# One distance product from bands of coordinates, and odd and even sums taken from PSUM by VectorE

### Which function is being tuned?

```python
# layer 0: attention, 8 heads of 16
scores = einsum('bhid,bhjd->bhij', q, k) / math.sqrt(HD) + edge_bias
scores = where(adj_mask[:, None], scores, -inf)
out = einsum('bhij,bhjd->bhid', softmax(scores), v)   # then @ W_o.T
# layer 1: convolution, messages by distance, gated unit
h = relu(_bn(_conv1d(xc, conv1_w, 0)))
h = _bn(_conv1d(h, conv2_w, 8))                       # 17 taps
x_conv = relu(h + xc)
s = x @ w_se.T + b_se                                 # 3 coordinates
sq = sum(s * s, axis=-1)
dist = sq[:, :, None] + sq[:, None, :] - 2.0 * einsum('bnd,bmd->bnm', s, s)
A = exp(-dist) * mask
msg = relu(x @ w_msg.T + b_msg)
x_nmp = einsum('bnm,bmd->bnd', A, msg)
gi = concat([x_conv, x_nmp]) @ w_ih.T + b_ih; gh = x @ w_hh.T + b_hh
r = sigmoid(gi_r + gh_r); z = sigmoid(gi_z + gh_z)
nn_ = tanh(gi_n + r * gh_n)
return (1.0 - z) * nn_ + z * x
```

### What does the change do?

- The coordinates of the four matrices become four bands of 32 partitions of one 128x128 tile, by four float32 products of 32 weight columns. Eight copies of the three coordinates stand in each band.
- ScalarE makes a scaled copy of it, and VectorE makes from both the operands U (128x128) and V (128x512, zero outside of each matrix's own band), by nine operations. V is no longer copied by DMA.
- The distances of all four matrices are one fp32r product of 512 columns. Its exponential is written over it in PSUM, later in ScalarE's order, and VectorE multiplies from there.
- VectorE takes the odd and the even sums from PSUM in four operations; ScalarE's copy of the odd sums goes.
- On TensorE the coordinates' product stands behind the scores of matrix 3, the distances behind flip(2), and ghn ahead of the weighted sums. pair_taps(3, 6) stands ahead of flip(3) instead of behind it; the scores of the next group follow flip(3); the spread and the message product (nmp) come behind weigh(3).
- On ScalarE c_hi stands behind the exponentials of the next group's matrix 0; on VectorE the maximum of these scores stands ahead of aT, and y and n_lo are later. GpSimd takes the first layer's rstd behind the second's.
- At the set-up the weight blocks are 36 instead of 37, in 9 batches instead of 10, and about 15 small VectorE operations make the columns that pick rows.

```diff
-        odd = sb("odd", [P, G, HALF + 2])
-        odd_sub = sb("odd_sub", [P, G, HALF])
         odd_res = sb("odd_res", [P, G, HALF])
-        U = sb("U", [P, G, P])
-        V = sb("V", [P, G, P])
+        kind = sb("kind", [P, 6])
+        pick = sb("pick", [P, 7])
+        coord_scaled = sb("coord_scaled", [P, P])
+        coord_hi = sb("coord_hi", [P, P], F32R)
+        U = sb("U", [P, P], F32R)
+        V = sb("V", [P, G, P], F32R)
         msg = sb("msg", [P, G, P])
...
-        ps_adjT, ps_s3, ps_v = bank[4], bank[4], bank[5]
+        ps_adjT, ps_v = bank[4], bank[5]
+        ps_coord, ps_u, ps_v_side, ps_s3 = (bank[7][:, i * P:(i + 1) * P] for i in range(4))
...
-                if has(t - 1):
-
-                    groups(sp, u_made, t - 1)
-                    sp.dma_start(V[0:3, :, :], U[0:3, :, :]).then_inc(v_rows, 16)
-                    sp.dma_start(V[64:67, :, :], U[32:35, :, :]).then_inc(v_rows, 16)
...
                 if has(l):
-                    groups(act, s_full, l)
-                    groups(act, dist_full, l - 1)
-                    count(act, v_rows, 32 * l)
-                    for row, f in ((0, ACT.Identity), (32, ACT.Square)):
-                        last = nc.scalar.activation(U[row:row + 3, :, :].rearrange("p b n -> p (b n)"),
-                                                    ps_s3[row:row + 3, :], f, bias=se_bias[row:row + 3, :])
-                    last.then_inc(u_made, 1)
-                if has(l):
...
                 if has(l):
-                    groups(act, odd_full, l)
-                    groups(act, odd_added, l - 1)
-                    nc.scalar.activation(odd[:, :, :], ps_odd, ACT.Copy).then_inc(odd_made, 1)
+                    groups(act, s_full, l)
+                    groups(act, coord_split, l - 1)
+                    nc.scalar.activation(coord_scaled[:, :], ps_s3, ACT.Identity, bias=pick[:, 6:7], scale=pick[:, 4:5]
+                                         ).then_inc(coord_made, 1)
                 copy_probT(0)
                 if opening:
                     high_qk(0, p)
                     high_qk(1, p)
                 exp(t, 2)
-                if has(l):
-                    groups(act, dist_full, l)
-                    groups(act, AT_made, l - 1)
-                    nc.scalar.activation(near[:, :], ps_dist, ACT.Exp, scale=2.0).then_inc(near_made, 1)
                 copy_probT(1)
                 exp(t, 3)
                 copy_probT(2)
                 if has(l):
-                    groups(act, nmp_full, l)
-                    groups(act, gin_full, l - 1)
-                    nc.scalar.activation(n_hi[:, :], ps_nmp, ACT.Copy).then_inc(n_hi_made, 1)
+                    groups(act, dist_full, l)
+                    groups(act, AT_made, l - 1)
+                    nc.scalar.activation(ps_dist, ps_dist, ACT.Exp, scale=2.0).then_inc(near_made, 1)
+                copy_probT(3)
                 if has(t):
...
-                copy_probT(3)
+                if has(l):
+                    groups(act, ghn_full, l)
+                    groups(act, rg_made, l - 1)
+                    nc.scalar.activation(ghn[:, :], ps_ghn, ACT.Identity,
+                                         bias=vec[:, V_HH + 2:V_HH + 3]).then_inc(ghn_made, 1)
                 if has(t):
                     groups(act, spread_full, t)
                     groups(act, wo_full, t - 1)
                     nc.scalar.activation(aT[:, :], ps_spread, ACT.Copy).then_inc(spread_made, 1)
                 if has(l):
-                    groups(act, ghn_full, l)
-                    groups(act, rg_made, l - 1)
-                    nc.scalar.activation(ghn[:, :], ps_ghn, ACT.Identity,
-                                         bias=vec[:, V_HH + 2:V_HH + 3]).then_inc(ghn_made, 1)
-                    groups(act, y_made, l)
+                    groups(act, nmp_full, l)
                     groups(act, gin_full, l - 1)
-                    nc.scalar.activation(c_hi[:, :], y[:, :], ACT.Relu).then_inc(c_hi_made, 1)
+                    nc.scalar.activation(n_hi[:, :], ps_nmp, ACT.Copy).then_inc(n_hi_made, 1)
...
                     exp(p, 0)
+                if has(l):
+                    groups(act, y_made, l)
+                    groups(act, gin_full, l - 1)
+                    nc.scalar.activation(c_hi[:, :], y[:, :], ACT.Relu).then_inc(c_hi_made, 1)
...
-                def even_columns():
+                def odd_sums():
+
+                    if has(l):
+                        groups(dve, odd_full, l)
+                        groups(dve, coord_made, l)
+                        groups(dve, res_made, l)
+                        groups(dve, c_lo_made, l - 1)
+                        groups(dve, c_hi_made, l - 1)
+                        V_.scalar_tensor_tensor(odd_res[:, :, :], ps_odd[:, :, 1:HALF + 1], minus_scale[:, :],
+                                                res_halves[:, :, :, 1], ALU.mult, ALU.add)
+                        V_.scalar_tensor_tensor(y_halves[:, :, :, 0], ps_odd[:, :, 0:HALF], scale12[:, 1:2],
+                                                res_halves[:, :, :, 0], ALU.mult, ALU.add).then_inc(odd_taken, 1)
+
+                def even_sums():
 
                     if has(l):
                         groups(dve, even_full, l)
-                        groups(dve, odd_made, l)
-                        V_.tensor_tensor(odd_sub[:, :, :], ps_even, odd[:, :, 1:HALF + 1], ALU.add)
-                        groups(dve, c_lo_made, l - 1)
-                        groups(dve, c_hi_made, l - 1)
-                        V_.tensor_tensor(y_halves[:, :, :, 0], ps_even, odd[:, :, 0:HALF], ALU.add
-                                         ).then_inc(odd_added, 1)
-                        groups(dve, odd_added, l)
-                        groups(dve, res_made, l)
-                        V_.scalar_tensor_tensor(odd_res[:, :, :], odd_sub[:, :, :], minus_scale[:, :],
-                                                res_halves[:, :, :, 1], ALU.mult, ALU.add).then_inc(odd_res_made, 1)
-                    denominator(t, 3)
-                    if has(l):
-                        V_.scalar_tensor_tensor(y_halves[:, :, :, 0], y_halves[:, :, :, 0], scale12[:, 1:2],
-                                                res_halves[:, :, :, 0], ALU.mult, ALU.add)
+                        groups(dve, odd_taken, l)
+                        V_.scalar_tensor_tensor(odd_res[:, :, :], ps_even, minus_scale[:, :], odd_res[:, :, :],
+                                                ALU.mult, ALU.add)
+                        V_.scalar_tensor_tensor(y_halves[:, :, :, 0], ps_even, scale12[:, 1:2], y_halves[:, :, :, 0],
+                                                ALU.mult, ALU.add).then_inc(odd_added, 1)
...
+                    odd_sums()
+                    if has(l):
+                        groups(dve, odd_taken, l)
+                        V_.scalar_tensor_tensor(ps_coord, ps_s3, se_bias[:, :], coord_scaled[:, :], ALU.add, ALU.mult)
+                        V_.scalar_tensor_tensor(coord_hi[:, :], ps_s3, se_bias[:, :], coord_scaled[:, :],
+                                                ALU.add, ALU.mult).then_inc(coord_split, 1)
+                        groups(dve, coord_split, l)
+                        V_.tensor_scalar(ps_u, ps_coord, kind[:, 1:2], pick[:, 2:3], ALU.mult, ALU.add)
+                        V_.tensor_scalar(ps_v_side, ps_coord, kind[:, 4:5], pick[:, 3:4], ALU.mult, ALU.add
+                                         ).then_inc(coord_picked, 1)
+                        groups(dve, coord_picked, l)
+                        groups(dve, dist_full, l - 1)
+                        V_.scalar_tensor_tensor(U[:, :], coord_hi[:, :].bitcast(F32), pick[:, 0:1], ps_u, ALU.mult, ALU.add)
+                        for b in range(G):
+                            rows = slice(BAND * b, BAND * b + BAND)
+                            last = V_.scalar_tensor_tensor(V[rows, b], coord_hi[rows, :].bitcast(F32), pick[rows, 1:2],
+                                                           ps_v_side[rows, :], ALU.mult, ALU.add)
+                        last.then_inc(uv_made, 1)
                     denominator(t, 2)
-                if has(l):
-                    groups(dve, near_made, l)
-                    groups(dve, adjT_made, l)
-                    V_.tensor_tensor(AT[:, :, :].rearrange("p b n -> p (b n)"),
-                                     AT[:, :, :].rearrange("p b n -> p (b n)"), near[:, :], ALU.mult
-                                     ).then_inc(AT_made, 1)
+                even_sums()
                 if has(t - 2):
...
-                even_columns()
-                if has(l):
-                    groups(dve, n_hi_made, l)
-                    groups(dve, gin_full, l - 1)
-                    V_.tensor_tensor(n_lo[:, :], ps_nmp, n_hi[:, :].bitcast(F32), ALU.subtract
-                                     ).then_inc(n_lo_made, 1)
+                denominator(t, 3)
+                if has(l):
```

(148 more changed lines are left out.)

31 lines of the change are left out of this document (14 added, 17 removed).

### What does the profiler show before the change?

The page is one execution under the profiler, slowest core; times in us unless marked ns, Lnnn a source line. Parts: engine busy times, 40 slices in busy tenths (PEclk is TensorE's granted clock), DMA queues, the critical chain, the costliest instruction groups (busy, mean ns, idle before and its releaser), DMA issues. The chain is left out here.

```text
span 622.7 us, 14938 instructions
## 1 busy us (share of the span) xinstructions
PE 566.6 (91%) x4922; PEld 505.7 (81%) x4922; DVE 459.2 (74%) x968; ACT 478.1 (77%) x1550; POOL 469.1 (75%) x338
## 2 busy tenths in 40 slices
PE   3564899999999999999999999999999999999995
PEld 2453888889898888888898888888898888888884
DVE  3683588787887878787887878787887878776444
ACT  2374696969787896969797897969697887959541
POOL 6948186978979696978979696978879696963150
PEclk9869699999999999999999999999999999999998
DMA  6919181826446281926345281917355371900000
GB/s 202 228 59 192 61 179 35 204 63 172 91 132 121 93 177 34 207 63 173 81 143 111 102 168 34 213 58 179 75 151 102 113 140 35 220 20 12 8 20 17
DMA packets 51532, 69.85 MB, mean 112 GB/s; under 512 B 4537, under 2 KB 38992, under 8 KB 47280
## 3 DMA queue, kind: packets, MB, share of 16 engines
q1 hardware_dynamic: 51504, 69.50, 46.1%
HBM read 48.32 MB, written 20.97 MB: 111 GB/s over the span
## 5 line engine op out<-in xcount | busy, mean ns | idle before, releaser
L539 ACT ACTIVATE prob<-prob,minus_max 128x128 f32<-128x128 f32 x512 | 198.2, 397 | 10.9 <-DVE minus_max L779 10.9
L418 POOL TENSOR_TENSOR prob<-prob,neg 128x1024 f32<-128x1024 f32 x64 | 157.9, 2467 | 5.0
L414 POOL TENSOR_TENSOR prob<-adj_t,we 128x1024 f32<-128x1024 f32 x64 | 124.0, 1938 | 14.1 <-PE ps_t L1096 9.4
L539 ACT ACTIVATION_READ_ACCUMULATOR prob<-prob,minus_max 128x1 f32 x512 | 100.2, 196 | 0.0
L779 DVE TENSOR_REDUCE minus_max<-prob 128x8 f32<-128x1024 f32 x64 | 77.7, 1215 | 1.2
L1096 PE MATMUL ps_t<-ident,prob 128*128 128x128 f32 x512 | 69.0, 278 | 2.0 <-ACT probT L550 2.0
L550 ACT ACTIVATE probT<-ps_t 128x512 f32<-128x512 f32 x128 | 69.0, 595 | 0.0
L737 DVE TENSOR_TENSOR prob<-ps_s,prob 128x1024 f32<-128x1024 f32 x48 | 57.8, 1203 | 14.1 <-PE ps_s L1007 14.0
L1096 PEld LDWEIGHTS ps_t<-ident,prob 128*128 128x128 f32 x512 | 57.6, 142 | 8.9 <-issue 3.4
L477 POOL TENSOR_TENSOR late<-ghn,late 128x512 f32<-128x512 f32 x15 | 24.3, 1619 | 39.2 <-issue 36.6
L1108 PE MATMUL ps_s<-probT,v_pad 128*32 128x128 f32 x1024 | 39.2, 278 | 14.9 <-ACT probT L550 14.9
(11 more groups left out here) (217 smaller groups left out, 1731.3 us busy)
## 6 DMA issues: line engine op xcount, KB each, us to landing
Q<-qk_dram SPq DMA_DIRECT2D x64, 256.0 KB, 4.4
qk_dram<-q_split SPq DMA_DIRECT2D x16, 512.0 KB, 2.8
qk_dram<-k_split SPq DMA_DIRECT2D x16, 512.0 KB, 3.5
K<-qk_dram SPq DMA_DIRECT2D x32, 256.0 KB, 7.5
K<-qk_dram SPq DMA_DIRECT2D x64, 128.0 KB, 8.0
xt<-in_x_dram SPq DMA_DIRECT2D x16, 256.0 KB, 4.1
adj_t<-in_adj_dram SPq DMA_DIRECT2D x16, 256.0 KB, 2.7
xr<-in_x_dram SPq DMA_DIRECT2D x16, 256.0 KB, 2.8
```

Of the source, the lines that this page charges most:

```text
L414: gp.tensor_tensor(prob[:, b], adj_t[:, parity, b].unsqueeze(1).broadcast_to([P, H, P]), we[:, :].unsqueeze(2).broadcast_to([P, H, P]), AL ...
L418: gp.tensor_tensor(prob[:, b], prob[:, b], neg[:, b].unsqueeze(1).broadcast_to([P, H, P]), ALU.add).then_inc(edge_made, 1)
L539: last = nc.scalar.activation(prob[:, b, h], prob[:, b, h], ACT.Exp, bias=minus_max[:, b, h:h + 1], accum_out=sums[:, b, h:h + 1])
```

### How long did it take before?

| | |
|---|---|
| median of 3 runs | 626.69 us |
| the profiled execution | 624.51 us, span 622.7 us |
| TensorE products (PE) | 566.6 us busy, 91% of the span, 4922 instructions |
| TensorE weight loads (PEld) | 505.7 us, 81% |
| ScalarE (ACT) | 478.1 us, 77% |
| GpSimd (POOL) | 469.1 us, 75% |
| VectorE (DVE) | 459.2 us, 74% |
| PE busy from 200 to 300 us of the span | 97.61 us of 100 |
| granted TensorE clock, mean of the execution | 0.973 |

### Did it help?

The kernel now needs 2.0% more time.

The changed kernel takes 639.14 us, the median of 4 runs (637.96 to 642.65), against 626.83 us before (one run more than in the table ahead of the prediction): a ratio of 1.0204, with a 95% interval of 1.0159 to 1.0248. It is slower by about 12.3 us. The profiled execution of the changed kernel has a span of 637.1 us, 14.4 us more than the 622.7 us of before.

What follows compares the result with a forecast made beforehand. The prediction took TensorE to bound the repeated steps: 16.3 us of its work plus 6.4 us of an old pause, less 12.8 us of new waits, gave 9.9 us saved from 626.7 us. It forecast 617 us, range 606 to 628 us.

Steps and rivals of the forecast that it cites:

- 1.02 us less of TensorE's work: TensorE, each of 16 steps: 0.36 us from the coordinates and 0.66 us from the distances, 16.3 us over the kernel.
- old pause: TensorE before the weighted sums: ScalarE's lighter row removes about 0.4 of 0.80 us, 6.4 us over the kernel.
- two new waits: Pair taps for VectorE's even sums, 0.3 us; scores for ScalarE's copies, 0.5 us; together 12.8 us lost over the kernel.
- The coordinates' 0.69 us: TensorE, each step: three 512-column products of 0.69 us become four 32-row products of 0.33 us, saving 0.36 us.
- The distances' 0.66 us saved: TensorE, each step: 0.89 us until the next product becomes one 512-column product of 0.23 us.
- the 0.3 us wait behind it: Before the pair taps: even sums must pass VectorE's coordinates chain of nine small operations; 0.3 us of waiting allowed.
- The scores behind the last flip: Next group's scores overwrite the flip's two PSUM banks and wait for ScalarE's copies of 1.09 us; 0.5 us allowed.
- The bound itself: Repeated steps: TensorE bounds the kernel; savings on other engines count only where TensorE waits for them.
- The set-up put down as even: Set-up: one batch of weights fewer and some small VectorE work more, counted as even.
- the last step as one like the others: Last step: TensorE's savings counted for each of 16 steps, with no separate loss for the last.
- The strongest way to the other side: Chain of nine VectorE operations late by 1.5 us instead of 0.3 us, ending at 636 us; slower by over 0.5%: 0.11.

### Why was the prediction wrong?

The prediction was 617 us, faster; the kernel takes 639.14 us, against 626.83 us before. Its sum for one step was 1.02 us less of TensorE's work, 0.4 us less of an old pause, and 0.8 us of two new waits: 0.62 us less. The repeated step is 0.44 us longer instead (35.31 against 34.87 us). **The main cause in the repeated step: what TensorE gained in work it gave back as waiting. It waits for VectorE at two places and for ScalarE at one, because products that had covered waits were removed or moved away, and because a longer row of VectorE stands ahead of the pair taps. With three pair taps put back between the last flip and the scores, the time fell by 8.8 us. The way to step 1 and the last step, to which the prediction gave no loss of their own, hold 8.6 us of the span's 14.4 us.** Against the prediction's 9.9 us saved, the span is off by 24.3 us; 13.8 us of this lie in the 13 repeated steps, the rest in the other three steps and the set-up.

- **The coordinates' 0.69 us counted as a saving: this step failed, and it failed in kind.** TensorE does not set the pace there. The projections may not start before VectorE's candidate sum is out of their bank, 4.1 us after the step's start both before (4.05) and after (4.12), and their third product needs the low part of hT, made at 4.65 and 4.73 us. The three products had filled that time. With them gone, the first convolution and the projections take 2.94 us together; with them in, all three took 2.88 us. With two of the three products left out of the kernel before and nothing else changed, the time was 627.39 us against 626.91 us, and the step 34.88 against 34.87 us: nothing for 0.46 us of work. That shows it for the kernel before, where a product of GpSimd holds the sum. In the changed kernel this product ends 0.7 us earlier in the step, but VectorE's row is later by an operation that took 1.50 us instead of 0.42 us; how much of the 0.69 us would have come without that was not run, and an estimate from the rows of ScalarE and VectorE is 0.5 us. The new product at its new place costs 0.36 us, as foreseen (0.33), so that the coordinates, put down as 0.36 us saved, cost 0.42 us.
- **The distances' 0.66 us saved and the 0.3 us wait behind it: the wait was undersized.** With 0.23 us for the product, as foreseen, the pair taps behind it wait 0.62 us for VectorE, and the saving is 0.04 us. The nine small operations of 128 columns take 3.1 us, 0.34 to 0.42 us each. With the four that fill V left out, the gap fell from 0.85 to 0.31 us, the step by 0.63 us and the time to 628.91 us.
- **The scores behind the last flip, put at 0.5 us: the right mechanism, undersized.** The wait is 0.90 us. Before, three pair taps and the spread, 1.63 us, lay between flip and scores and covered the copies. With three pair taps put back there alone, the time fell from 639.14 to 630.33 us, the most that any single edit that leaves the work whole gave back. With this new order alone put into the kernel before, the spread moved along with it, the time rose to 649.12 us.
- **The old pause of 0.80 us ahead of the second half of the weighted sums, 0.4 us of it to go: it went nearly whole, in part by luck.** The weighted sums of the first two matrices take 0.76 us less. The prediction laid this to ScalarE's lighter row, but ScalarE's copy comes only 0.53 us earlier in the step. The other part is that ghn's products, 0.71 us, were moved ahead of the weighted sums and fill the time of the pause. No run parts the two.
- **The bound itself.** TensorE starts one product after another almost without a gap, 97.6% busy from 200 to 300 us before the change, and this was read as TensorE setting the pace in the whole step. Busy time says that it always had something to do, not that it could have done the next thing earlier. The test is whether the inputs of what follows are already there: at the projections VectorE's sum ended 0.33 us before they started (246.26 and 246.59 us), and the low part of hT 0.19 us before the product that reads it (246.86 and 247.05 us), which leaves no room to gain 0.69 us.
- **The set-up put down as even, and the last step as one like the others: failed.** The last step, with no attention to hide behind, has the new chain in full view. It takes 4.9 us more, of which about 1.4 us are TensorE's pair taps at a granted clock of 0.53 after it had been busy for 2.56 us of 4 us. The start is 3.7 us later in the profiled execution; about 1 us of this can be scatter, since two more traces with the old set-up began step 1 1.0 us later than the first. A separate semaphore for the bias loads and the row pickers moved one step on, on top of the pair taps put back, gave 630.12 us, nothing. The loads of K are issued 1.28 us later. The four loads of 24 single values, which hold the queue for 2.87 us, put off the write of Q to DRAM by 0.30 us at most, and 1.0 us is that this write takes 3.8 us to land instead of 2.8 us. What slows it wasn't tested, and the cause of the late start stays open.
- **The strongest way to the other side, 636 us, came near the measured time but not by its mechanism.** It had the chain of nine operations late by 1.5 us a step; the pair taps wait 0.62 us for it. The rest came from the two places named first and third here and from the ends.

The Trainium skill says in "TensorE: Matmul & The Clock Gate", section "What's actually happening", that the engine is slow by default and activity lifts it to full rate; the clock's fall to 0.53 behind the thin stretch agrees. In "VectorE: DVE Perf Modes", section "Why PSUM operands drop a tier", it says that an operand in PSUM keeps a float32 operation at one element a cycle. The trace agrees in direction: in this step an operation with one tensor input on 128 columns within PSUM took 0.42 us, and its like on 512 columns in SBUF 0.42 to 0.43 us.

### What carries over to other kernels?

A product may be filler: before counting its removal as time saved, look whether the inputs of the next one are ready as soon as it could start, and if they come just in time, the saving is nothing. The other way round, a product can be moved into a wait: ghn's 0.71 us stands where a pause of 0.80 us was. When scores, flips and copies share a bank, some work of another bank has to stand between them, and moving it away costs a wait at every step (0.90 us here), also where no work is added. A chain of small VectorE operations is priced more by their number than by their size (0.34 to 0.42 us for 128 columns, 0.47 us for 256), and in the last step it stands uncovered.

### What did the runs show of the hardware?

- A float32 operation of VectorE got no shorter with fewer rows: four operations on 32 rows of 128 columns took 1.41 us together, 0.35 us each, as much as one on 128 rows (0.34 to 0.36 us).
- VectorE and GpSimd disturb each other in short operations too. In the changed step one tensor_scalar of 128x512 took 1.50 us beside a GpSimd product (248.54 to 249.93 us), where its neighbour of the same size took 0.43 us; 1.50 us is the median of 14 steps. Before the change the same operation took 0.42 us, and it was GpSimd's product that took longer, 1.67 us instead of 1.39 us. The Trainium skill's "GPSIMD Engine Reference", section "Specifications", says that GpSimd's SBUF interfaces are shared with VectorE for operations in a two-port mode or with two SBUF inputs, and this agrees:

```profile
248.38 0.43 DVE L964 TENSOR_SCALAR late<-late 128x512 f32<-128x512 f32 x1
248.72 1.50 DVE L965 TENSOR_SCALAR late<-late 128x512 f32<-128x512 f32 x1
```
```profile
248.54 1.39 POOL L480 TENSOR_TENSOR late<-ghn,late 128x512 f32<-128x512 f32 x1 [1.62 <-issue]
```

  The same two before the change:

```profile
243.99 0.42 DVE L918 TENSOR_SCALAR late<-late 128x512 f32<-128x512 f32 x1
```
```profile
243.87 1.67 POOL L477 TENSOR_TENSOR late<-ghn,late 128x512 f32<-128x512 f32 x1 [2.65 <-issue]
```

- Four float32 products with 32 weight columns each, on four different bands of output partitions, started so closely that all four took 0.36 us to the next instruction, where four with 128 columns take 0.81 us.
- A load of 24 single values to 24 partitions held SyncE's queue for 0.72 us (2.87 us for four), a load of one row of 128 values for 0.25 us.
